# The shared expert's work moved from a last stage into the first stage, with folds, pads and weight splits moved too

**Trace summary.** One profiled execution on the slowest core, in us unless ns is written; L12 is line 12 of the kernel. 1 busy time (PEld: TensorE's weight loads), 2 busy tenths in 40 slices (PEclk: granted clock), 3 DMA queues, 4 the chain that ended last, 5 costly groups with the idle time before them and its releaser, 6 DMA issues.

```text
span 779.3 us, 20747 instructions
## 1 busy us (share of the span) xinstructions
PE 732.8 (94%) x4320; PEld 618.3 (79%) x4321; DVE 486.9 (62%) x1896; ACT 349.8 (45%) x999; POOL 448.9 (58%) x412
## 2 busy tenths in 40 slices
PE   2999999999999998599799999989999999999998
PEld 2889999888887543288678888868888888888886
DVE  2668777777755487356356665646666666655666
ACT  2233323323232217356266666646666666653332
POOL 4437777777765478645375766656666666660000
PEclk9999999999999999799899999999999999999999
DMA  6734334334344796147497987968897988888876
GB/s 181 252 109 131 110 112 131 124 96 131 92 155 142 236 309 220 45 62 97 58 125 98 127 114 97 123 86 109 105 121 100 125 108 112 117 117 215 230 236 217
DMA packets 86729, 106.67 MB, mean 137 GB/s; under 512 B 41120, under 2 KB 44064, under 8 KB 84512
## 3 DMA queue, kind: packets, MB, share of 16 engines
q0 software_dynamic: 26688, 40.82, 38.6%
q1 hardware_dynamic: 57888, 55.58, 24.5%
q10 hardware_dynamic: 2112, 9.81, 3.7%
HBM read 48.36 MB, written 57.80 MB: 136 GB/s over the span
## 4 chain that ended last, share of the span: by engine, by line
PE 63%; POOL 15%; issue 12%; DMA 7%; DVE 1%; POOLq 1%; ACT 1%; SPq 0%; DVEq 0%; ACTq 0%
PE bank L662 60%; POOL q_rows L435 10%; DMA acc<-y_sb,tok_i 5%; POOL q_rows L443 3%; PE bank L833 2%; POOL bd L426 1%; DMA wrow<-in_cond_w,cidx 1%; DMA row_t<-t_rows 1%; POOL wrow L399 1%; PE bank L732 1%; POOL cidx L396 1%; DMA cond_i<-in_cond 0%; SPq L334 0%; DVEq L1187 0%; ACT sg L599 0%
## 5 line engine op out<-in xcount | busy, mean ns | idle before, releaser
L471 POOL DMA_INDIRECT acc<-y_sb,tok_i x144 | 231.2, 1606 | 146.9 <-DMA acc<-y_sb,tok_i 75.7
L662 PEld LDWEIGHTS bank<-qxT,m_tile 128*128 128x128 f32 x1152 | 151.1, 194 | 31.7 <-issue 18.3
L662 PE MATMUL bank<-qxT,m_tile 128*128 128x128 f32 x1152 | 156.1, 279 | 12.1 <-issue 10.7
L435 POOL DMA_INDIRECT q_rows<-rows,slot_i x128 | 128.8, 1007 | 56.8 <-issue 47.6
L662 PE MATMUL bank<-wd_hi,z_hi 128*128 (+1 forms) x352 | 154.5, 439 | 0.2 <-DVE z_lo L912 0.2
L634 ACT ACTIVATE y_sb<-bank,row_t 128x512 f32<-128x512 f32 x144 | 99.0, 687 | 123.0 <-PE bank L662 81.3
L662 PE MATMUL bank<-wd_lo,z_hi 128*128 (+1 forms) x352 | 140.3, 399 | 0.0
L662 PE MATMUL bank<-wd_hi,z_lo 128*128 (+1 forms) x352 | 140.1, 398 | 0.0
L1151 DVE TENSOR_TENSOR z<-sg,bank 128x256 f32<-128x256 f32 x176 | 74.1, 421 | 72.9 <-ACT sg L599 71.7
L599 ACT ACTIVATE sg<-bank 128x256 f32<-128x256 f32 x176 | 67.5, 383 | 72.6 <-PE bank L662 68.5
L1193 DVE CAST tok_i<-row_t 128x1 uint32<-128x1 f32 x144 | 22.1, 154 | 105.0 <-ACT y_sb L634 105.0
(11 more groups left out here) (144 smaller groups left out, 1243.2 us busy)
## 6 DMA issues: line engine op xcount, KB each, us to landing
stage<-in_gate_up ACTq DMA_DIRECT2D x9, 1024.0 KB
wd_raw<-in_down SPq DMA_DIRECT2D x34, 256.0 KB
xt<-in_x SPq DMA_DIRECT2D x32, 256.0 KB, 2.5
stage<-in_gate_up SPq DMA_DIRECT2D x8, 1024.0 KB
acc<-x SPq DMA_DIRECT2D x32, 256.0 KB, 3.2
m_all<-acc SPq DMA_DIRECT2D x32, 256.0 KB, 4.0
out<-m_all SPq DMA_DIRECT2D x32, 256.0 KB, 3.5
row_t<-q_rows SPq DMA_DIRECT2D x144, 10.0 KB
```

The source lines that it names most:

```text
L435: pool.indirect_dma_start(out=q_rows, out_offset=bass.IndirectOffsetOnAxis(ap=slot_i[:, w, k:k + 1], axis=0), in_=rows[:, w, k, :], in_off ...
L471: pool.indirect_dma_start(out=acc, out_offset=bass.IndirectOffsetOnAxis(ap=tok_i[:, p % U:p % U + 1], axis=0), in_=y_sb[:, p % U, :], in_o ...
L662: return pe.matmul(o, lhsT, rhs, start=start, stop=stop)
```

**Starting point.**

| | before |
|---|---|
| time, median of 3 | 781.93 us (780.93 to 782.12) |
| span of the profiled execution | 779.3 us |
| TensorE matmul busy | 732.8 us (94%) |
| VectorE, ScalarE, GpSimd busy | 486.9, 349.8, 448.9 us |
| chain that ended last, by engine | PE 63%, POOL 15%, issue 12%, DMA 7% |
| fold matmuls, 136 records | 63.1 us busy |
| DMA | 106.67 MB, 137 GB/s mean |

**Task.**

```python
# x: (128 batches, 32, 512); per batch an id into 16 condition matrices and one into 8 adapters
y  = einsum('bct,bcd->bdt', x, cond_w[id0])                      # 32x32 mix of the rows of a batch
x1 = x + y @ W_base.T + b_base + lora_mixture(y)                 # 8 rank-16 experts, top 2
h  = (x1 @ B[id1].T) @ A[id1].T                                  # rank 16, one of 8 adapters
scores = sigmoid(h @ gate_w.T) + bias; top 4 of 16, normalised   # cw
z  = silu(h @ Wg[e].T) * (h @ Wu[e].T)                           # 512 -> 256, 16 experts
out = x1 + sum_e cw_e * z_e @ Wd[e].T + (silu(h @ Sg.T) * (h @ Su.T)) @ Sd.T   # routed + shared
```

**Modification.**

- The shared expert's gate/up product, its nonlinearity (a tanh in place of silu, its half in the weights) and its down product run in each step of the first stage, and are added to x1 before the store. The last stage, t_rows and its loads are gone.
- x1 is stored into the output, and the expert tiles scatter-add there; the output is longer by 5 tiles for the pads and cut on the host. acc is gone.
- The pad rows of q_rows are filled by 16 plain stores early in the stage, in place of 16 scatters by GpSimd behind it.
- 11 of the 17 folds run in steps 1 to 31 of the first stage, 3 in steps 32 to 34, 3 behind it.
- Down weights of 4 experts are split within the first stage, those of 12 experts in the first tiles of the expert stage.
- The bias sum xt + base_b moves from VectorE to GpSimd, a tile index fewer is run (143 expert tiles), and the first stage is unrolled, without a hardware loop.

```diff
-NS = TOK * K1 // P + SPARE
+NS = TOK * K1 // P + E1 - 1
+FOLDS = [E1, *range(E1)]
+FOLD_AT = {1: [0], 4: [1], 7: [2], 10: [3], 13: [4], 16: [5], 19: [6], 22: [7], 25: [8], 28: [9], 31: [10],
+           32: [11], 33: [12], 34: [13]}
+FOLDS_AFTER = [14, 15, 16]
+EARLY = 4
+SPLIT_AT = {10: 0, 14: 1, 18: 2, 22: 3}
...
@@ SyncE
+                if 1 <= step <= 4:
+                    for e in range(4 * step - 4, 4 * step):
+                        sp.dma_start(q_rows[e * REGION:(e + 1) * REGION, :].rearrange("(p r) c -> p r c", p=P),
+                                     pad_big[:, :, :]).then_inc(s["filled"], 16)
...
@@ GpSimd
-            for e in range(E1):
-                pool.indirect_dma_start(
-                    out=q_rows, out_offset=bass.IndirectOffsetOnAxis(ap=pad_i[:, e:e + 1], axis=0),
-                    in_=pad_row[:, 0, :], in_offset=None).then_inc(s["pads"], 16)
...
+                if tile(step):
+                    with_bias(step)
...
@@ ScalarE
+                    act.wait_ge(s["sgu_mm"], t + 1)
+                    act.activation(sg[:, t % 2, :], S[:, 0:I1], ACT.Tanh, scale=0.5).then_inc(s["tanh"], 1)
+                    act.wait_ge(s["sz"], t + 1)
+                    act.copy(flat(z_hi[:, t % 2, :, :]), z[:, t % 2, :]).then_inc(s["sz_hi"], 1)
...
@@ TensorE, one step
+                if tile(step - 3):
+                    shared_gate_up(step - 3)
+                if tile(step):
+                    base(step)
+                if tile(step - 4):
+                    rank(step - 4)
+                if tile(step - 3):
+                    scores(step - 3)
+                    shared_down(step - 3)
+                if tile(step - 2):
+                    adapter_in(step - 2)
+                for k in FOLD_AT.get(step, []):
+                    fold(k)
+                if tile(step - 1):
+                    lora(step - 1)
...
@@ VectorE, behind the routing of the step
+                    dve.wait_ge(s["tanh"], t + 1)
+                    dve.scalar_tensor_tensor(out=sg[:, t % 2, :], in0=sg[:, t % 2, :], scalar=1.0, in1=S[:, 0:I1],
+                                             op0=ALU.add, op1=ALU.mult).then_inc(s["szz"], 1)
+                    dve.tensor_tensor(z[:, t % 2, :], sg[:, t % 2, :], S[:, I1:GU], ALU.mult).then_inc(s["sz"], 1)
...
+                    low(flat(z_lo[:, t % 2, :, :]), z[:, t % 2, :], flat(z_hi[:, t % 2, :, :]))\
+                        .then_inc(s["sz_lo"], 1)
...
+                    dve.wait_ge(s["sy_mm"], t + 1)
+                    dve.tensor_tensor(x1[:, t % U, :], x1[:, t % U, :], S[:, :], ALU.add).then_inc(s["o1_ready"], 1)
...
@@ the expert tiles (ScalarE, VectorE)
+                if isinstance(u, int) and EARLY <= V * u + p + EARLY < E1:
+                    high(V * u + p + EARLY)
...
+                if isinstance(u, int) and EARLY <= V * u + p + EARLY < E1:
+                    split_low(V * u + p + EARLY)
```

More of the change, by code:

```diff
@@ L70, in adaln_ffn_kernel @@
         tf = sb("tf", [P, 6, E1])
         ti = sb("ti", [P, 2, E1], I32)
-        pad_i = sb("pad_i", [P, E1], U32)
-        first_use = ExitStack()
-        def sb1(name, shape, dt=F32):
[L78 to L87, removed]
+        iota_s = sb("iota_s", [1, NS])
@@ new lines, in adaln_ffn_kernel @@
+        with nc.sbuf_tensor("ge", [1, NS, E1], F32) as ge, nc.sbuf_tensor("ts", [1, 4, NS], F32) as ts:
+            pass
+        y_sb = sb("y_sb", [P, U, D])
+        m_tile = sb("m_tile", [P, 2, GU])
+        first = ExitStack()
+        held = nc.sbuf_base
+        def sb1(name, shape, dt=F32):
+            return first.enter_context(nc.sbuf_tensor(name, shape, dt))
+        sb1("high_held", [P, EARLY * IC, D], F32R)
+        x1 = sb1("x1", [P, U, D])
+        gl0_sb = sb1("gl0_sb", [P, KC, E0 + E0 * R])
@@ L108, in adaln_ffn_kernel @@
         ab_sb = sb1("ab_sb", [P, KC, NA * R])
-        g1_sb = sb1("g1_sb", [P, KC, E1])
-        gate_q = sb1("gate_q", [P, E1 + R])
+        stage = [sb1(f"stage{b}", [P, KC, GU]) for b in range(3)]
+        aa_sb = sb1("aa_sb", [P, KC, NA * R])
+        part_i = sb1("part_i", [P, 1], I32)
+        c_i = sb1("c_i", [P, 1], I32)
+        c_f = sb1("c_f", [P, 1])
         own_i = sb1("own_i", [P, 1], I32)
         own = sb1("own", [P, 1])
[L113 to L132, removed]
+        gate_q = sb1("gate_q", [P, E1 + R])
+        iota_e = sb1("iota_e", [P, E1])
+        region_f = sb1("region_f", [P, E1])
         top0 = sb1("top0", [P, 8])
@@ L223, in adds, with passes, tile, flat @@
             return 16 * (V // U * u + p // U) + 16
[L225 to L229, removed]
+        def passes(eng, n, count, lag, lead, body):
+            first_u = -(-(lag + n) // n)
+            last_u = (count - lead) // n
+            for i in range(-lead, first_u * n):
                 body(i // n, i % n)
-                if i == 0 and after_lead:
-                    after_lead()
-            with eng.Fori(first, last) as u:
+            with eng.Fori(first_u, last_u) as u:
                 for p in range(n):
                     body(u, p)
-            for i in range(last * n, count + lag):
+            for i in range(last_u * n, count + lag):
                 body(i // n, i % n)
[L239 to L245, removed]
+        def tile(t):
+            return 0 <= t < NT
+        def flat(ap):
+            return ap.rearrange("p c t -> p (c t)")
         block = ctx.enter_context(nc.Block())
@@ L294, in _ @@
-            passes(sp, U, NT, 6, 0, step)
-            for n in range(NT, NE * IC):
-                sp.dma_start(wd_raw[:, n, :], down[:, n, :]).then_inc(s["wd_in"], 16)
-            with sp.Fori(4, (NE + 1) // 3) as u:
-                for b in range(3):
-                    sp.wait_ge(s["m_mm"], 3 * u + b - 3)
-                    sp.dma_start(stage[b], gate_up[3 * u + b - 1]).then_inc(st_in[b], 16)
+            sp.dma_start(cond_i[:, :], cond).then_inc(s["cond_in"], 16)
+            sp.dma_start(xt[:, 0, :], xr[0:P, :]).then_inc(x_in[0], 16)
@@ new lines, in _ @@
+            for c in range(KC):
+                sp.dma_start(stage[1][:, c, :], base_w[:, c, :]).then_inc(base_w_in[c], 16)
+            sp.dma_start(gl0_sb[:, :, :], gate_lora0).then_inc(s["gl0_in"], 16)
+            sp.dma_start(xt[:, 1, :], xr[P:2 * P, :]).then_inc(x_in[1], 16)
+            sp.dma_start(lb0_sb[:, :], lora_b0).then_inc(s["lb0_in"], 16)
+            sp.dma_start(ab_sb[:, :, :], adapter_b).then_inc(s["ab_in"], 16)
+            sp.dma_start(aa_sb[:, :, :], adapter_a).then_inc(s["aa_in"], 16)
@@ new lines, in store, with load_stage @@
+            def store(t):
+                sp.wait_ge(s["o1_ready"], t + 1)
+                sp.dma_start(out[t * P:(t + 1) * P, :], x1[:, t % U, :]).then_inc(x1_out[t % U], 16)
+            def load_stage(k):
+                sp.wait_ge(s["m_mm"], k - 2)
+                sp.dma_start(stage[k % 3][:, :, :], gate_up[FOLDS[k]]).then_inc(st_in[k % 3], 16)
+            sent = 3
+            for step in range(NT + 4):
+                t = step + 3
+                if tile(t):
+                    if t >= U:
+                        sp.wait_ge(s["x1_ready"], t - U + 1)
+                    sp.dma_start(xt[:, t % U, :], xr[t * P:(t + 1) * P, :]).then_inc(x_in[t % U], 16)
+                if step == 1:
+                    sp.wait_ge(s["pad_ready"], 2)
+                if 1 <= step <= 4:
+                    for e in range(4 * step - 4, 4 * step):
+                        sp.dma_start(q_rows[e * REGION:(e + 1) * REGION, :].rearrange("(p r) c -> p r c", p=P),
+                                     pad_big[:, :, :]).then_inc(s["filled"], 16)
+                if 9 <= step <= 12:
+                    for n in range(U * (step - 9), U * (step - 9) + U):
+                        sp.dma_start(q_rows[E1 * REGION + n * P:E1 * REGION + (n + 1) * P, :],
+                                     pad_row[:, n % U, :]).then_inc(s["spare_out"], 16)
+                if step + 4 in SPLIT_AT:
+                    e = SPLIT_AT[step + 4]
+                    sp.dma_start(wd_raw[:, IC * e:IC * e + IC, :], down[:, IC * e:IC * e + IC, :])\
+                        .then_inc(wd_in[e], 16)
+                if tile(step - 4):
+                    store(step - 4)
+                done = sum(len(FOLD_AT.get(i, [])) for i in range(step))
+                while sent < min(done + 3, NE):
+                    load_stage(sent)
+                    sent += 1
@@ L305, in _ @@
+            for k in range(sent, NE):
+                load_stage(k)
             sp.wait_ge(s["tables"], 3)
-            sp.wait_ge(s["pads"], 16 * E1)
             sp.wait_ge(s["spare_out"], 16 * SPARE)
@@ new lines, in scatter @@
+            def scatter(t):
+                if t == 0:
+                    pool.wait_ge(s["filled"], 16 * E1)
+                pool.wait_ge(s["w_ready"], t + 1)
+                pool.wait_ge(s["rank_step"], 4 * (t + 1))
+                pool.sem_inc(s["pool_held"])
+                for k in range(K1):
```

(172 more changed lines are left out.)

903 lines of the change are left out of this document (333 added, 570 removed).

**After the run.** New time over old: 1.0279, so slower.

The changed kernel took 803.61 us, median of 4 runs (801.27 to 805.46), beside 781.76 us for the kernel before, median of 4: a ratio of 1.0279, 95% interval 1.0246 to 1.0313. It is slower by about 22 us, where 778 us was forecast.

The account below looks back on a forecast made before the run. TensorE was taken as the limit of the first stage. 782 + 73 + 5 - 77 - 2.4 - 12 + 6 + 5 = 779.6 us; with some bubbles filled by folds, likeliest 778 us, range 764 to 797 us.

Parts of the forecast that it names:

- Shared matmuls: First stage: 32 tiles each get a gate/up and a down product, 2.29 us of matmuls each, about +73 us.
- The last stage gone: End of the kernel: the last stage goes, 32 x 2.40 = 77 us less; its loads and stores were hidden already.
- a drain of the last scatter-add: End of the kernel: the last scatter-add must drain where a plain store ended before, about +5 us.
- The pause between the stages: Before the first expert product: pads leave the chain and most folds move ahead of it, an estimated 12 us back.
- Bubbles in the stage: First stage: VectorE, with about 2 us more a tile, comes to nearly the new 9.5 us step; 5 us added.
- The forecast's way to a slower end: First stage: TensorE waits for the shared chain through VectorE, 0.5 us a step, giving 794 us; slower by over 0.2%: 0.35.
- Splits of 12 experts in the first expert tiles: Expert stage: remaining splits load ScalarE and VectorE beyond 2.40 us in each of the first tiles, about +6 us.
- one tile fewer: Expert stage: one spare expert tile is no longer run, 2.4 us less.

**Why the prediction was wrong.**

The forecast was 778 us, in a range of 764 to 797 us. The measured 803.6 us lies above it, 22 us slower than the kernel before. Moving the shared expert is not what made it so: its matmuls cost 73 us in the first stage, and 72 us went at the end. The loss has two causes. Between the last steps of the first stage and the first expert results the changed kernel leaves TensorE idle and at half clock (about 12 us), and the tiles that experts without tokens now get stall the expert stage (10 us). Point by point:

- **Shared matmuls, 32 x 2.29 = 73 us more in the first stage: right.** A step without a fold went from 7.18 to 9.45 us, 2.27 us more, 73 us in 32 steps. With the shared expert's work left out, the changed kernel had its first expert result 68 us earlier and took 63 us less (one run).
- **The last stage gone (77 us) and a drain of the last scatter-add in its place (5 us), so -72 us: right in sum.** From the last eviction of an expert tile to the end it was 81.6 us and is 9.6, so -72.0. The move exchanges one for the other, as TensorE bounds both places.
- **The pause between the stages, 12 us back: this step failed, and by sign.** The prediction took it that with the 16 pad scatters out of the chain and most folds moved ahead, the expert stage would start 12 us earlier than the rest of the sum says. The interval from the last rank to the first expert product did shrink, from 47.5 to 19.9 us. But it was no pause: 9 of the 17 folds had run in it, and TensorE was idle for 13.6 us, 3.9 of them for a fold's PSUM bank and 8.6 for the first expert tile's input. The changed kernel has 3 folds and 8.4 us of idle time there, so 5.1 us came back, not 12. More than that was lost beside it. In the last steps of the first stage TensorE waits up to 2.1 us for each shared down product: 8.2 us idle from 355 to 390.6 us, at a granted clock of 0.90, where the last 28 us ahead of the last rank had 0.6 us idle and clock 1.00. And behind the idle 5.75 us after the folds, while the tables of the expert tiles and their first rows are got ready (the tables alone take 15 us, and only three folds cover them), it runs 10.6 us at clock 0.50, where it had 0.85. In all, the first expert tile was evicted 84.7 us later, where 73 + 5 - 12 = 66 had been reckoned. Of the 84.7, 73 are the shared matmuls, 6.9 more idle time (30.2 us before, 37.1 after), and the other 4.8 matmuls that take longer, as they do at the lower clock (0.63 us in place of 0.40 for one of 128x512). That the arrangement is the cause was shown by rearranging alone: with the folds of the last steps run ahead of the shared down product, the kernel without empty tiles fell from 793.7 to 786.9 us and the clock of these steps came back to 1.00, and with three more folds behind the stage, in three banks, it fell to 782.4 us.
- **Bubbles in the stage, 5 us: right in size, for a reason that does not hold.** From 60 to 340 us TensorE idles for 4.4 us, where before it was 1.7 us from 60 to 278 us. But the prediction had VectorE close to the new step of 9.5 us, and its own figures do not give that: 23.05 of 30 us at 7.18 us a step are 5.5 us, and with 2 us more 7.5. Measured, VectorE is busy for 18.8 us from 110 to 140 us. The forecast's way to a slower end, a wait of 0.5 us in each of 32 steps, did not come; the same chain cost its time in the last steps, where nothing stood beside it.
- **Splits of 12 experts in the first expert tiles, 6 us more, and one tile fewer, 2.4 us less: not seen as such.** VectorE's split is 1.2 us a tile there, yet from the second tile on the period is 2.35 to 2.46 us, against 2.40. Without the empty tiles the expert stage was 361.7 us long with 143 tiles, where it had been 361.3 with 144. So about 3 us beyond the tiles' own were lost somewhere in the stage; where is open.
- **What the forecast did not have at all: the tiles of empty experts, 10 us.** It has no term for the diff's max(tiles, 1). Three experts get no token, each now gets a tile, and at each change of expert the next scatter-add waits until the ones before have landed, 5.4 us a tile in place of 2.4. Without these tiles the changed kernel took 793.67 us in place of 803.61 (in another set of runs; by the ratios to the kernel before it is 13.5 us); with them the kernel before took 796.73 us in place of 784.57, measured side by side.

So the outcome, in the profiled runs: -72.0 at the end, +84.7 in front, of which 73 is the shared expert and 12 idle time and clock net of the pads taken away, and +10.2 for the expert stage: +22.9 us. The sum of the forecast was -2.4 us; of the 25.3 us between, 18.7 lie in front and 6.6 in the expert stage. With the empty tiles skipped and the front rearranged, the ratio to the kernel before was 0.9980 (0.9958 to 1.0001): the two edits give back as much as had been lost.

What stays open is how the front's share divides among the last steps, the banks and the wait for the tables. The run that reached 782.4 us changed the number of folds behind the stage, their banks, and by a wait their start together; three more folds behind the stage without more banks, and with the empty tiles, gave 804.4 us, no gain that can be told.

**What to carry to other kernels.**

Moving matmuls from one stage that TensorE bounds to another gains nothing by itself; what decides is what remains to cover the dependent chains at the seams. Before spending filler work such as folds inside a full stage, count how much of it the serial stretch behind (here 15 us of tables) and the emptied pipeline will need. Giving it more than one PSUM bank went along with the gain here, but was not tried alone. A grouped stage whose scatter-adds wait at each change of group pays for the group, however empty: look at every rounding of counts in a diff, and at the data.

**What the runs showed that was not expected.**

- A change of expert costs a scatter-add about 5.3 to 6.3 us from issue to issue, where 1.9 us is usual; one such change between long experts hardly shows (a tile period of about 3 us), but several in a row make TensorE wait (periods of 5.4 to 6.0 us); the kernel has four PSUM banks and four buffers for results to bridge it. Experts with a single tile do this in the kernel before too.
- Waits of 2 us spread over the last steps cost more than themselves: the granted clock was 0.90 from 355 to 390.6 us, and 1.00 once they were filled with folds, and the time fell by 6.7 us where the waits for the shared chain's z_lo were 4.3.
- Busy time of TensorE stayed at 733 us though the changed kernel has about 6 us less matmul work, an estimate from 32 transposes of 0.11 us and one tile of 2.4 us less: matmuls at the lower clock last longer, and the mean clock was 0.974 in place of 0.985. With the front rearranged and the empty tiles skipped the clock was 0.983 and the busy time 727.2 us.
